# Two early loads moved from ScalarE's DMA queue to SyncE's

**Profile.** The page is one execution under the profiler, slowest core; times in us unless marked ns, Lnnn a source line. Parts: engine busy times, 40 slices in busy tenths (PEclk is TensorE's granted clock), DMA queues, the critical chain, the costliest instruction groups (busy, mean ns, idle before and its releaser), DMA issues.

```text
span 55.1 us, 1827 instructions
## 1 busy us (share of the span) xinstructions
PE 46.5 (84%) x624; PEld 30.6 (56%) x624; DVE 32.4 (59%) x83; ACT 17.4 (32%) x23; POOL 12.2 (22%) x28
## 2 busy tenths in 40 slices
PE   2998898999999938939999999599999999999000
PEld 1673765577457706627457776467667676653000
DVE  2944889827854858408554767299860596535200
ACT  0080160019402804009501930197064407400000
POOL 5900000004400606006400630195222240000000
PEclk9999999999999999999999999999999999999975
DMA  0699899999999999999999999999999999999960
GB/s 0 167 287 295 302 382 382 399 390 385 396 385 385 385 381 384 385 382 388 391 385 384 385 382 384 396 385 394 375 356 353 403 402 388 412 403 397 357 228 28
DMA packets 10636, 19.35 MB, mean 351 GB/s; under 512 B 1090, under 2 KB 1410, under 8 KB 10626
## 3 DMA queue, kind: packets, MB, share of 16 engines
q1 hardware_dynamic: 10114, 18.37, 90.4%
q10 hardware_dynamic: 512, 0.85, 5.6%
HBM read 21.05 MB, written 4.19 MB: 458 GB/s over the span
## 4 chain that ended last, share of the span: by engine, by line
SPq 38%; PE 28%; DMA 16%; issue 10%; DVE 1%
SPq L190 27%; PE out_ps L401 23%; DMA w_sb<-in_L_cond_W 14%; SPq L144 6%; PE xt_ps L369 4%; SPq L155 4%; DMA ids_row<-in_itok_B 2%; DVE x_sb L345 1%; SPq L152 1%; PE out_ps L381 0%; PE out_ps L389 0%
## 5 line engine op out<-in xcount | busy, mean ns | idle before, releaser
L401 PE MATMUL out_ps<-w_sb,xt_sb 128*32 128x256 f32 x512 | 29.9, 381 | 2.9 <-DMA w_sb<-in_L_cond_W 2.7
L401 PEld LDWEIGHTS out_ps<-w_sb,xt_sb 128*32 128x32 f32 x512 | 18.0, 109 | 12.7 <-issue 5.1
L180 POOL COPY w_sb<-w_sb x14 | 10.1, 727 | 31.9 <-DMA w_sb<-in_L_cond_W 30.7
L341 DVE TENSOR_TENSOR x_sb<-out_ps,x_sb 128x512 f32<-128x512 f32 x15 | 10.3, 690 | 10.4 <-PE out_ps L401 9.3
L180 DVE COPY w_sb<-w_sb x28 | 13.6, 531 | 4.7 <-DMA w_sb<-in_L_cond_W 4.0
L226 ACT ACTIVATE w_sb<-w_sb x14 | 8.8, 629 | 14.6 <-DMA w_sb<-in_L_cond_W 12.3
L226 ACT ACTIVATE xt_sb<-xt_ps 128x1024 f32<-128x1024 f32 x8 | 8.1, 1017 | 13.4 <-PE xt_ps L369 13.4
L369 PEld LDWEIGHTS xt_ps<-ident,x_sb 128*128 128x128 f32 x64 | 8.3, 208 | 2.9 <-issue 2.9
L369 PE MATMUL xt_ps<-ident,x_sb 128*128 128x128 f32 x64 | 9.8, 296 | 0.0
L412 PE MATMUL out_ps<-idle 128*128 128x256 bf16 x25 | 5.0, 379 | 1.1 <-DVE idle L267 1.1
L412 PEld LDWEIGHTS out_ps<-idle 128*128 128x128 bf16 x25 | 3.1, 133 | 2.5 <-DVE idle L267 1.1
(11 more groups left out here) (44 smaller groups left out, 9.3 us busy)
## 6 DMA issues: line engine op xcount, KB each, us to landing
w_sb<-in_L_cond_W SPq DMA_DIRECT2D x64, 256.0 KB, 5.5
x_sb<-in_x SPq DMA_DIRECT2D x6, 512.0 KB, 7.1
out<-x_sb SPq DMA_DIRECT2D x6, 512.0 KB, 5.8
x_sb<-in_x ACTq DMA_DIRECT2D x3, 256.0 KB, 3.1
out<-x_sb SPq DMA_DIRECT2D x3, 256.0 KB, 4.1
x_sb<-in_x SPq DMA_DIRECT2D x1, 256.0 KB, 4.8
out<-x_sb SPq DMA_DIRECT2D x2, 128.0 KB, 3.2
table<-in_L_cond_b ACTq DMA_DIRECT2D x1, 64.0 KB, 4.7
```

Source lines behind the costliest of these rows:

```text
L180: copy(slot(slots[2 * i + 1]), slot(slots[2 * i])).then_inc(w_copied[mine], 1)
L341: nc.vector.tensor_tensor(x_sb[:, g], out_ps[g % OUT_BANKS][:], x_sb[:, g], ALU.add).then_inc(added, 1)
L401: made = nc.tensor.matmul(rows_ps(g, j)[b * M:(b + 1) * M], xt_sb[:, g // 2 % XT_RING, g % 2, j, e, b * M:(b + 1) * M], matrix(g * G + b)[ ...
```

**Timings so far.**

- time, median of 3 (lowest to highest): 57.2 us (56.79 to 57.35)
- time of the profiled execution: 56.85 us
- its span: 55.1 us
- TensorE matmuls, busy: 46.5 us, 84% of the span
- VectorE, busy: 32.4 us, 59%
- ScalarE / GpSimd, busy: 17.4 us / 12.2 us
- DMA: 19.35 MB, mean 351 GB/s
- longest part of the chain that ended last, by line: SyncE's queue at the matrix loads (L190), 27%
- next: products of TensorE (L401), 23%

**Task.**

```python
# x: (64, 64, 256), cat_ids: (64,), W: (64, 256, 256), b: (64, 256)
selected_W = W[cat_ids]
selected_b = b[cat_ids]
out = jnp.einsum('bsd,bdh->bsh', x, selected_W) + selected_b[:, None, :]
return x + out
```

**Change tried.** The third group of x is requested on SyncE's queue behind the second matrix, and the bias table on the same queue behind the fourth matrix, ahead of the fourth group of x. ScalarE's queue has only the first two groups of x.

```diff
                 for b in range(G):
                     load_matrix(g * G + b, ids[b] * (D * H))
+                    if g == 0 and b == 1:
+                        load_x_head(sp, 2)
                 if g == 0:
+                    sp.dma_start(table[:, :], bias).then_inc(table_loaded, 16)
                     load_x_head(sp, 3)
             sp.wait_ge(source_made, 1)
...
         @block.scalar
         def _(act):
-            for g in range(3):
+            for g in range(2):
                 load_x_head(act, g)
-            act.dma_start(table[:, :], bias).then_inc(table_loaded, 16)
```

**Forecast.** The prediction took DMA delivery of matrices as the bound, unless TensorE fell over 2.48 us behind. Idle DMA added 0 to 0.4 us, SyncE's lateness and the table's wait nothing, giving 57.5 us, range 56.7 to 58.9.

**Outcome.** New time over old: 1.0201, so slower.

| | before | after |
|---|---|---|
| time, median (lowest to highest), 6 runs each | 57.04 us (56.53 to 57.35) | 58.34 us (57.88 to 59.15) |
| ratio, 95% interval | | 1.0201 (1.0157 to 1.0246) |
| time of the profiled execution / its span | 56.85 / 55.1 us | 58.39 / 56.5 us |
| TensorE matmuls, busy | 46.5 us | 47.0 us |
| DMA | 19.35 MB, mean 351 GB/s | 19.35 MB, mean 342 GB/s |

The change makes the kernel 2.0% slower.

The account below looks back on a forecast made before the run.

Parts of the forecast that it names:

- SyncE's lateness: SyncE's queue after the two added requests: issues about 1 us later, absorbed because it asks faster than the engines move.
- What bounds the end: Whole kernel: DMA delivery of matrices sets the end, unless TensorE falls behind by more than 2.48 us.
- Idle DMA at the start: Before the first matrix: only 512 KB to move, lasting until about 3.6 us, so 0 to 0.4 us idle.
- The table's wait: Before the gather: table at 7.8 to 9.2 us, first products 1 to 2.3 us later, absorbed by 2.48 us of waits.
- The strongest way to slower: At the table wait: TensorE's clock falls, its lateness passes 2.48 us, and the end comes at about 58.7 us.

Follow-up runs that it names:

- both costs together: Kernel before with two 32-byte requests in SyncE's queue and TensorE's gather held until the first four matrices have landed: ratio 1.0173, median 58.11 us.

**Why the prediction was right on the bound and wrong on SyncE's lateness.**

The kernel went from 57.04 to 58.34 us, 2.0% slower (1.6 to 2.5). The main cause is that SyncE's queue carries two requests more ahead of the fifth matrix, so that it asks for every matrix from there on about 1.16 us later, and the DMA engines move less: 335 GB/s instead of 391 between 8 and 16 us. From 2 to 16 us that is 430 KB, or 1.11 us of transfer at 387 GB/s, and it is not made up later, as both kernels then move 385 to 389 GB/s. Two requests of 32 bytes in the same places, with nothing else changed, cost 1.4% (0.7 to 2.2). The same loads asked for late on ScalarE's queue, with SyncE as before, cost nothing: 1.0002 (0.9961 to 1.0043).

**What bounds the end.** The prediction said that the end goes by when the DMA engines deliver matrices. That held: the last wait of TensorE for matrices ended at 36.72 instead of 35.56 us, 1.16 us later, its last products started 1.12 us later, and the span ended 1.4 us later. With the two requests of 32 bytes that wait ended at 36.02, and with the loads late on ScalarE's queue at 35.51.

**Idle DMA at the start, 0 to 0.4 us.** The prediction counted this for the shorter list of bytes asked for first. It came out at the low end: between 2 and 8 us the engines moved 303 GB/s before and 306 after.

**SyncE's lateness: the step that failed.** The prediction had the lateness almost right (about 1 us, measured 1.16), and then took it as absorbed, since SyncE "asks for 256 KB each 0.5 us and the engines take 0.7". The term stood at 0 in the sum and measured about 1.1 us. The step sets an average against an average and takes each request to move 256 KB. Requests for matrices that are there already move nothing (they are issued in 0.07 to 0.10 us, and only 19.35 MB move in all), and reading addresses takes time in which SyncE asks for nothing (0.54 us for eight, 0.97 us for sixteen); in the kernel after this leaves 1.10 us without a byte asked for ahead of 9.48 us, and 2.27 us ahead of 15.05. The DMA engines dip at both times, to about 200 GB/s at 9.6 and at 14 us.

The path from the lateness to the dips stays open. The kernel before has both gaps and no dip, and the plain account, that its engines had more left to do, fails for the second: by the count of requests it had about 1.2 MB asked for and not yet moved at the end of its gap (13.87 us), and the kernel after about 1.5 MB at 14 us, where it dips. Nor did a run delay SyncE without a request more in its queue, so the delay and the requests themselves are not told apart. But the bytes moved from 2 to 16 us, in one execution each, fall with SyncE's lateness: 4,898 to 4,986 KB in three kernels with SyncE on time, 4,900 with 0.51 us (x's third group moved alone), 4,842 with 0.75 (the table moved alone), 4,650 with 0.86 (two requests of 32 bytes) and 4,516 with the change's 1.16.

The Trainium skill, page "DMA: Bandwidth & Descriptors", section "Issuing engines are not separate DMA queues", says that starting DMAs on several engines "will only save the time on the sequencer it takes to initiate the DMA, which is usually small relative to the DMA itself". The runs agree on what is saved: on ScalarE's queue the late loads cost nothing (1.0002), on SyncE's 2.0%. But here the time on the sequencer was not small against the transfer: two requests, of 0.42 and 0.48 us, put the queue 1.16 us back, where a matrix of 256 KB takes about 0.68 us at 387 GB/s. Two requests of 32 bytes cost 1.4%, so the measurement decides.

**The table's wait.** Forecast: the table at 7.8 to 9.2 us, TensorE's products 1 to 2.3 us late, and TensorE's later waits for matrices, 2.48 us in the kernel before, take this up. Measured: the gather at 9.29, the products 2.47 us late, and with the clock at the lower level 3.8 us by the next transposes (14.71 instead of 10.90). It was taken up for the most part nonetheless: with TensorE alone held back until the first four matrices had landed, its products starting at 12.56 us and at the lower clock too, the time was 1.004 of before (1.000 to 1.008).

**The strongest way to slower.** It named a falling clock and a lateness of more than 2.48 us, with the end at about 58.7. Both came, and the time came near, but not by them: with TensorE alone held back they cost about 0.4%.

So the likeliest time, 57.5 us, was too low by 0.8, and within 1% had been given a higher chance than slower, 0.46 to 0.40. The sum of 0 to 0.4 us on 57.2 reaches 57.6 at most, and no term leads to the range's upper end of 58.9 or to the 58.7 of the way to slower. That the range of 56.7 to 58.9 held 58.34 was luck: what filled it is the lateness that the text had dismissed.

**What stays open.** How the loss divides between x and the table isn't settled: with x's third group alone moved the ratio was 1.0025 (0.9973 to 1.0078), but the ten runs scattered from 56.78 to 58.64 us with a median of 57.70; with the table alone moved it was 1.0168 (1.0116 to 1.0219), with TensorE late as well. Nor is it settled what makes up the rest above the 1.4%: both costs together, in a kernel that left x and the table where they were, gave 1.0173 (1.0098 to 1.0248).

**What to carry to other kernels.**

Where one queue keeps the DMA engines full, each request put into it holds up all that follow, however small it is (two of 32 bytes put the queue 0.86 us back here); put early side loads on the queue of an engine that is idle then. Don't judge by mean rates whether a late queue catches up: look for stretches in which it asks for nothing (skipped loads, address reads, waits), and compare the bytes moved before and after them. And a wait of the arithmetic engine that its later waits absorb is cheap, even a long one, as long as the DMA engines stay fed.

**What the runs showed of the hardware.**

The DMA engines dipped with work left. From 13.8 to 14.4 us in the kernel after their busy share was 0.65 to 0.69, though by the count of requests more than 1 MB was asked for and not yet moved: by 13.1 us x's first four groups and the table (1.1 MB), fourteen matrices (3.7) and a pair of x (0.5) were asked for, 5.3 MB, and at 306 GB/s from 2 to 8 us and 335 from there, 306 x 6 + 335 x 6, about 3.8 MB had moved by 14 us. The kernel before had asked for the same 5.3 MB at the end of its gap at 13.87 us and moved 303 x 6 + 391 x 5.87, about 4.1 MB; it did not dip. The trace has sixteen completion marks for each large request. For the first 512 KB pair of x on SyncE's queue the first and the last of them came at 15.05 and 15.67 us in the kernel before, and at 15.59 and 17.46 in the kernel after, 0.6 and 1.9 us apart. From the next pair on they are 2.1 to 2.2 us apart in the kernel before as well, while it moves 385 GB/s, so such a spread does not by itself mean a loss. Why the engines fall out of step was not tried.

TensorE's clock did not follow the length of a wait alone. Idle for 2.86 us before the bias gather, it fell to the lower level in the kernel after (granted 0.57 between 11.5 and 14.7 us). Idle for only 1.65 us there, in the kernel with two requests of 32 bytes and TensorE held back, it fell too (0.58 between 11.1 and 14.3 us). Idle for 2.28 us with the loads late on ScalarE's queue, it stayed at full speed (1.00 from 8.7 to 12 us).
